# Statistics of the first two norms combined ahead of the last piece, and the last quad of a 3x3 convolution taken in another order

### What is the reference?

```python
out = relu(bn(conv1x1(x, w1) + b1, g1, be1))      # 512 -> 128 channels: "first norm"
out = relu(bn(conv3x3(out, w2) + b2, g2, be2))    # 128 -> 128: "second norm"
out = bn(conv1x1(out, w3) + b3, g3, be3)          # 128 -> 512
x = relu(x + softplus(residual_scale)[0] * out)
out = conv1x1(conv3x3(conv1x1(x)))                # second block, scalar biases
x = relu(out * rscale[0] + rbias[0] + x)
```

### What does the change do?

DVE's statistics of units 0 to 14 are merged ahead of the last unit, into `tail_stats[1:3]` as mean and variance times count, with the count in `tail_stats[0]`; the last unit's six numbers go behind them and the last bn_aggr reads 9 numbers, not 96. The square root takes eps as its bias. L815 moves to POOL, which does it ahead of clearing the padding. The last quad of the 3x3 runs its products in the order 2, 3, 0, 1; M2 is copied twice by ACT, M3 added by two DVE instructions, then -M0 completes the second unit and M1 the first one, each with its sum. Sums and squares of all but the last unit are added up ahead.

```diff
+        u0m_ready = sem("u0m_ready")           # with the others
 POOL
+            pool.wait_ge(u0h_ready, 2)
+            pool.wait_ge(stats_done, U - 1)
+            split_low(flat(wu0[1][:, 6:12, :]), flat(us0[:, :, :]), flat(wu0[0][:, 6:12, :])).then_inc(u0m_ready, 1)
             pool.wait_ge(conv1_done, U)
 ACT
             def square_root(n, w=1):
                 act.wait_ge(var_ready, n)
+                if n == 1:
+                    nc.scalar.activation(std[:, 0:1], mv[:, 1:2], ACT.Sqrt, bias=eps[:, 0:1]).then_inc(std_ready, 1)
+                    return
             def evacuate2(q):
+                bank = 4 * (q % 2)
+                if q == Q - 1:
+                    act.wait_ge(conv2_done, 4 * q + 1)
+                    nc.scalar.activation(y[:, q, N:NQ], ps[:, bank + 2, 0:N], ACT.Copy, scale=0.5)
+                    nc.scalar.activation(y[:, q, 0:N], ps[:, bank + 2, 0:N], ACT.Copy, scale=0.5).then_inc(y2a_ready, 1)
+                    return
-            def square2_last(k):
-                act.wait_ge(*((y2e_ready, Q) if k == 0 else (y2_ready, Q)))
+            def square2_last(i, k):
+                act.wait_ge(*((y2e_ready, 1) if i == 0 else (y2_ready, Q)))
-            square2_last(0)
-            square2_last(1)
+            square2_last(0, 1)
+            square2_last(1, 0)
 DVE
+            nc.vector.memset(eps[:, :], EPS)
+            nc.vector.memset(tail_stats[:, 0:1], float((U - 1) * N))
-            for u in range(U - 3, U - 1):
-                gather1(u)
+            gather1(U - 3)
...
-            dve.wait_ge(u0h_ready, 2)
+            dve.wait_ge(u0h_ready, 1)
...
+            gather1(U - 2)
+            dve.wait_ge(stats_done, U - 1)
+            chain(nc.vector.bn_aggr(tail_stats[:, 1:3], stats[:, :, :].rearrange("p g s -> p (g s)")))
+            nc.vector.tensor_scalar(tail_stats[:, 2:3], tail_stats[:, 2:3], float((U - 1) * N), None, ALU.mult)
             dve.wait_ge(conv1_done, U)
-            nc.vector.bn_stats(stats[:, U - 1, :], ps[:, XS - 1, 0:N]).then_inc(stats_done, 1)
+            nc.vector.bn_stats(tail_stats[:, 3:9], ps[:, XS - 1, 0:N]).then_inc(stats_done, 1)
-                chain(nc.vector.bn_aggr(mv[:, :], stats[:, :, :].rearrange("p g s -> p (g s)")))
-                nc.vector.tensor_scalar(var_eps[:, 0:1], mv[:, 1:2], EPS, None, ALU.add).then_inc(var_ready, 1)
+                nc.vector.bn_aggr(mv[:, :], tail_stats[:, :]).then_inc(var_ready, 1)
+                dve.wait_ge(var_ready, n)
+                nc.vector.tensor_scalar(var_eps[:, 0:1], mv[:, 1:2], EPS, None, ALU.add)
+            def y2_mix(q):
+                dve.wait_ge(conv2_done, 4 * q + 2)
+                dve.wait_ge(y2a_ready, q + 1)
+                m = ps[:, 4 * (q % 2) + 3, 0:N]
+                nc.vector.scalar_tensor_tensor(y[:, q, N:NQ], m, -0.5, y[:, q, N:NQ], ALU.mult, ALU.add)
+                nc.vector.scalar_tensor_tensor(y[:, q, 0:N], m, 0.5, y[:, q, 0:N], ALU.mult, ALU.add).then_inc(y2b_ready, 1)
+            def y2_unit(q, k):
+                dve.wait_ge(conv2_done, 4 * q + 4 - k)
+                dve.wait_ge(y2b_ready, q + 1)
+                part = slice(k * N, k * N + N)
+                nc.vector.scalar_tensor_tensor(y[:, q, part], ps[:, 4 * (q % 2) + 1 - k, 0:N], -1.0 if k else 1.0, y[:, q, part], ALU.mult, ALU.add,
+                                               accum_out=sum2s[:, 2 * q + 1 - k:2 * q + 2 - k]).then_inc(y2e_ready if k else y2_ready, 1)
-            nc.vector.tensor_tensor(flat(wu0[1][:, 6:12, :]), flat(us0[:, :, :]), flat(wu0[0][:, 6:12, :]).bitcast(F32), ALU.subtract).then_inc(u0l_ready, 1)
-                y2_sum(q)
+                if q < Q - 1:
+                    y2_sum(q)
-            y2_last(Q - 1)
+            y2_mix(Q - 1)
+            y2_unit(Q - 1, 1)
+            dve.wait_ge(y2e_ready, 1)
+            chain(nc.vector.reduce_sum(total2[:, 0:1], sum2s[:, 0:U - 1], AXIS.X))
+            dve.wait_ge(square_ready, Q - 1)
+            chain(nc.vector.reduce_sum(total2[:, 1:2], square2s[:, 0:Q - 1], AXIS.X))
+            chain(nc.vector.tensor_scalar(total2[:, 1:2], total2[:, 1:2], 1.0 / COUNT, None, ALU.mult))
+            y2_unit(Q - 1, 0)
             dve.wait_ge(y2_ready, Q)
-            chain(nc.vector.reduce_sum(total2[:, 0:1], sum2s[:, :], AXIS.X))
-            chain(nc.vector.tensor_scalar(mean2[:, 0:1], total2[:, 0:1], 1.0 / COUNT, None, ALU.mult))
-            nc.vector.tensor_tensor(mean2[:, 1:2], mean2[:, 0:1], mean2[:, 0:1], ALU.mult)
+            chain(nc.vector.tensor_scalar(mean2[:, 0:1], sum2s[:, U - 1:U], total2[:, 0:1], 1.0 / COUNT, ALU.add, ALU.mult))
+            chain(nc.vector.scalar_tensor_tensor(rest2[:, 0:1], mean2[:, 0:1], mean2[:, 0:1], total2[:, 1:2], ALU.mult, ALU.subtract))
+            dve.wait_ge(square_ready, Q)
+            nc.vector.scalar_tensor_tensor(rest2[:, 1:2], square2s[:, Q - 1:Q], 1.0 / COUNT, rest2[:, 0:1], ALU.mult, ALU.subtract)
             (mean_off, mean_ready as before)
             dve.wait_ge(square_ready, Q + 1)
-            chain(nc.vector.reduce_sum(total2[:, 1:2], square2s[:, :], AXIS.X))
-            chain(nc.vector.scalar_tensor_tensor(var_eps[:, 0:1], total2[:, 1:2], 1.0 / COUNT, mean2[:, 1:2], ALU.mult, ALU.subtract))
+            chain(nc.vector.scalar_tensor_tensor(var_eps[:, 0:1], square2s[:, Q:Q + 1], 1.0 / COUNT, rest2[:, 1:2], ALU.mult, ALU.add))
 PE
-                    pe.wait_ge(u0l_ready, 2)
+                    pe.wait_ge(u0m_ready, 1)
-                for k in range(4):
+                for k in range(4) if q < Q - 1 else (2, 3, 0, 1):
                     pe.wait_ge(v0l_ready, 2 * (q - 1) + k // 2 + 1)
```

More of the change, by code:

```diff
@@ L135, in build @@
         par, scal = small("par", NPAR), small("scal", NSC)
-        stats = small("stats", U, 6)
+        stats, tail_stats = small("stats", U - 1, 6), small("tail_stats", 9)
         sum2s, square2s = small("sum2s", U), small("square2s", Q + 1)
-        total2, mean2 = small("total2", 2), small("mean2", 2)
+        total2, mean2, rest2 = small("total2", 2), small("mean2", 1), small("rest2", 2)
         mv = small("mv", 2)
+        eps = small("eps", 1)
         scale1, shift1, scale2, shift2 = (small(n, 1) for n in ("scale1", "shift1", "scale2", "shift2"))
@@ L167, in build @@
         dve_done, pool_done = sem("dve_done"), sem("pool_done")
-        w1h_ready, w1l_ready, us0_ready, u0h_ready, u0l_ready = (
-            sem(n) for n in ("w1h_ready", "w1l_ready", "us0_ready", "u0h_ready", "u0l_ready"))
+        w1h_ready, w1l_ready, us0_ready, u0h_ready, u0l_ready, u0m_ready = (
+            sem(n) for n in ("w1h_ready", "w1l_ready", "us0_ready", "u0h_ready", "u0l_ready", "u0m_ready"))
         wch_ready, wcl_ready, wdh_ready, wah_ready, wb_ready = (
@@ L442, in evacuate2 @@
             def evacuate2(q):
+                bank = 4 * (q % 2)
[4 more added lines that the diff above has]
+                    return
                 act.wait_ge(conv2_done, 4 * q + 2)
-                bank = 4 * (q % 2)
                 nc.scalar.activation(y[:, q, N:NQ], ps[:, bank, 0:N], ACT.Copy, scale=-1.0)
@@ L453, in square2 @@
                 nc.scalar.activation(squares[:, :], y[:, q, :], ACT.Square, accum_out=square2s[:, q:q + 1]).then_inc(square_ready, 1)
-            def square2_last(k):
-                act.wait_ge(*((y2e_ready, Q) if k == 0 else (y2_ready, Q)))
+            def square2_last(i, k):
+                act.wait_ge(*((y2e_ready, 1) if i == 0 else (y2_ready, Q)))
                 act.wait_ge(square_ready, Q - 1)
                 part = slice(k * N, k * N + N)
-                nc.scalar.activation(squares[:, part], y[:, Q - 1, part], ACT.Square, accum_out=square2s[:, Q - 1 + k:Q + k]).then_inc(square_ready, 1)
+                nc.scalar.activation(squares[:, part], y[:, Q - 1, part], ACT.Square, accum_out=square2s[:, Q - 1 + i:Q + i]).then_inc(square_ready, 1)
             act.wait_ge(pad_ready, 2)
@@ L797, in y2_last @@
                 nc.vector.scalar_tensor_tensor(y[:, q, 0:N], m, 0.5, y[:, q, 0:N], ALU.mult, ALU.add,
-                                               accum_out=sum2s[:, 2 * q:2 * q + 1]).then_inc(y2e_ready, 1)
+                                               accum_out=sum2s[:, 2 * q:2 * q + 1])
                 nc.vector.scalar_tensor_tensor(y[:, q, N:NQ], m, -0.5, y[:, q, N:NQ], ALU.mult, ALU.add,
@@ L1146, in _ @@
             for q in range(1, Q):
-                for k in range(4):
+                for k in range(4) if q < Q - 1 else (2, 3, 0, 1):
                     pe.wait_ge(v0l_ready, 2 * (q - 1) + k // 2 + 1)
-                    if k == 0 and q > 1:
+                    if q > 1 and k == (0 if q < Q - 1 else 2):
                         pe.wait_ge(y2_ready, q - 1)
```

### What did one profiled run look like?

One profiled execution on the slowest core, in us unless ns is written; L12 is line 12 of the kernel. 1 busy time (PEld: TensorE's weight loads), 2 busy tenths in 40 slices (PEclk: granted clock), 3 DMA queues, 4 the chain that ended last, 5 costly groups with the idle time before them and its releaser, 6 DMA issues.

```text
span 281.8 us, 3922 instructions
## 1 busy us (share of the span) xinstructions
PE 269.6 (96%) x1482; PEld 249.7 (89%) x1482; DVE 235.8 (84%) x373; ACT 195.9 (70%) x266; POOL 30.8 (11%) x32
## 2 busy tenths in 40 slices
PE   7999999999999988999999999999999999999990
PEld 3588886899999957968898999999999999999990
DVE  1497887999999568789899799797997997979592
ACT  3487763689868649659795855976958939383683
POOL 0000001000000029918000202002002000000000
PEclk9999999999999999999999999999999999999998
DMA  7999904000000010000000000040050040523187
GB/s 247 410 426 422 422 21 178 22 0 2 0 0 0 2 38 0 2 0 1 2 0 0 0 2 0 3 199 28 2 228 0 28 202 0 228 101 130 57 343 286
DMA packets 6818, 28.44 MB, mean 101 GB/s; under 512 B 912, under 2 KB 3472, under 8 KB 5904
## 3 DMA queue, kind: packets, MB, share of 16 engines
q1 hardware_dynamic: 6512, 27.79, 24.7%
q10 hardware_dynamic: 288, 0.40, 0.4%
HBM read 15.35 MB, written 12.85 MB: 100 GB/s over the span
## 4 chain that ended last, share of the span: by engine, by line
PE 84%; DVE 8%; ACT 4%; DMA 1%; issue 1%; ACTq 0%; SPq 0%; DVEq 0%
PE ps L1120 32%; PE ps L1106 20%; PE ps L1109 10%; PE ps L1087 8%; PE ps L1078 6%; PE ps L1191 4%; ACT x L607 2%; PE ps L1174 2%; PE ps L1168 2%; DMA x<-x_dram 1%; DVE vl L804 1%; DVE x L961 1%; DVE x L919 1%; ACT at L524 0%; PE ps L1220 0%
## 5 line engine op out<-in xcount | busy, mean ns | idle before, releaser
L562 ACT ACTIVATE x<-x,shift 128x784 f32<-128x784 f32 x32 | 30.1, 948 | 12.7 <-DVE x L919 12.4
L919 DVE SCALAR_TENSOR_TENSOR x<-ps,scale,x 128x784 f32<-128x784 f32 x32 | 32.6, 1029 | 1.0 <-PE ps L1109 0.8
L924 DVE TENSOR_TENSOR xl<-x,xh 128x784 fp32r<-128x784 f32 x28 | 26.8, 994 | 7.8 <-ACT xh L569 7.8
L1120 PE MATMUL ps<-vh,wu0h 128*128 128x364 f32 (+1 forms) x96 | 32.2, 336 | 0.9 <-ACT vh L468 0.7
L1120 PE MATMUL ps<-vh,wu0l 128*128 128x364 f32 (+1 forms) x96 | 32.0, 333 | 0.0
L1120 PE MATMUL ps<-vh,wu1l 128*128 128x364 f32 (+1 forms) x96 | 32.0, 333 | 0.0
L1120 PE MATMUL ps<-vh,wu1h 128*128 128x364 f32 (+1 forms) x96 | 31.9, 333 | 0.0
L961 DVE SCALAR_TENSOR_TENSOR x<-ps,scal,x 128x784 f32<-128x784 f32 x31 | 31.4, 1026 | 0.0
L1120 PE MATMUL ps<-vl,wu0h 128*128 128x364 f32 (+1 forms) x96 | 30.8, 334 | 0.0
L569 ACT ACTIVATE xh<-x 128x1568 fp32r<-128x1568 f32 x14 | 21.1, 1509 | 2.5 <-PE ps L1109 2.4
L1120 PE MATMUL ps<-vl,wu1h 128*128 128x364 f32 (+1 forms) x96 | 21.6, 333 | 0.0
(11 more groups left out here) (203 smaller groups left out, 700.6 us busy)
## 6 DMA issues: line engine op xcount, KB each, us to landing
x<-x_dram SPq DMA_DIRECT2D x15, 784.0 KB, 7.7
out_dram<-x SPq DMA_DIRECT2D x6, 1568.0 KB, 5.2
out_dram<-x SPq DMA_DIRECT2D x7, 392.0 KB, 3.7
raw<-w_dram SPq DMA_DIRECT2D x1, 1088.0 KB, 5.1
raw<-w_dram SPq DMA_DIRECT2D x1, 576.0 KB, 8.6
raw<-w_dram SPq DMA_DIRECT2D x2, 256.0 KB, 3.1
x<-x_dram ACTq DMA_DIRECT2D x2, 196.0 KB, 4.0
x<-x_dram SPq DMA_DIRECT2D x2, 196.0 KB, 4.1
```

What stands on the lines that cost most here:

```text
L562: nc.scalar.activation(x_quad(q, c), x_quad(q, c), ACT.Relu, bias=shift3[:, c:c + 1]).then_inc(x1_ready, 1)
L919: nc.vector.scalar_tensor_tensor(x_quad(q, c), ps[:, bank:bank + 2, 0:N], scale3[:, c:c + 1], x_quad(q, c), ALU.mult, ALU.add).then_inc(s_ ...
L924: nc.vector.tensor_tensor(pair(xl[:, c, :]), x_quad(q, c), pair(xh[:, c, :]).bitcast(F32), ALU.subtract).then_inc(xl_ready, 1)
L1120: return nc.tensor.matmul(by_row(ps[:, bank, 0:N])[:, :, a:RW - b], wu[part][:, TILE[k] + dw, :], by_row(v[:, k, :])[:, :, b:RW - a], star ...
```

### How fast was the old version?

| what | us |
|---|---|
| three runs: 282.18, 282.97, 284.28; median | 282.97 |
| the profiled execution, its own time | 283.54 |
| span of that execution in the profile | 281.8 |

### What was predicted before the run?

PE was taken to bound the kernel, with gains in serial pieces ahead of its stretches: first norm 0.24, 3x3 0.55, second norm 0.6, together 1.4 us off the 282.97 median, giving 281.6 us; 8 in 10 for 280.5 to 282.9.

### What happened to the run time?

The kernel now needs 0.63% less time.

The changed kernel takes 281.59 us (median of 12 runs, 280.58 to 282.39), the kernel before 283.41 in 12 runs beside it (282.18 to 284.47): ratio 0.9937, 95% interval 0.9919 to 0.9955, so 1.3 to 2.3 us less, 1.8 at the middle. The forecast was 281.6 and 1.4 us less. The profiled execution has a span of 280.5 us; before, 281.8.

The account below looks back on a forecast made before the run.

Parts of the forecast that it names:

- The merge of 9 numbers: First norm: the last merge reads 9 numbers instead of 96 and takes 0.25 us, not 0.59, saving 0.34 us.
- my two ends: First norm's merge: cheap end, shortest DVE instruction of 0.15 us, saves 0.44; dear end, bn_stats' rate per number, saves 0.13.
- The affine select holding gr: First norm: gr, with two SBUF operands, falls inside POOL's affine select and is held, costing 0.10 us (bounds 0 and 0.29).
- The first quad: 3x3, first quad: with L815 off DVE's queue, PE's stall ahead of quad 1 goes, 0.51 us gained.
- Quad 4: 3x3: PE's stall of 0.24 us ahead of quad 4 shrinks to about 0.1, 0.14 us gained.
- Quad 7: 3x3, last quad: order 2, 3, 0, 1 needs both low halves first; 0.1 us lost, up to 0.96 possible.
- The second norm: After the 3x3's last product: one unit remains instead of two and six small instructions instead of seven, 0.6 us gained.
- The pause: Second norm: DVE's unexplained 0.43 us standstill between the square root's signal and gr was kept in the forecast.
- my rival with it: Rival: the second norm's pause and the small losses go too, giving 280.8 to 281.1 us; chance 0.22.
- given back at quad 7: Rival: DVE paces the 3x3 and the new order returns its gain; stage gives 0 to 0.1, 282.1 us; chance 0.13.
- The multiplication: Rival, first norm: POOL's subtraction holds the merged variance's multiplication, delaying the last bn_stats by 0.9, 282.4 us; chance 0.07.
- The late POOL: Rival, first norm: POOL's subtraction starts late and holds the mean offset; 1.4 us later, 283.2 us in all; chance 0.05.

Follow-up runs that it names:

- e_merge_only: The kernel before with the first norm's part of the change alone (early merge, last merge over 9 numbers, eps as bias): 282.19 us, ratio 0.9961.
- e_old_tail: The changed kernel with the last quad's order and the second norm put back as in the kernel before: 282.05 us, ratio 0.9948.

### Why was the prediction right?

It was right in the time and in what the parts do; the sum of 1.4 stands against 1.8 in the runs and 1.91 by stages. Step by step:

- *The merge of 9 numbers*: 0.25 was taken, 0.20 measured; saving 0.39 for 0.34, seen alone in e_merge_only. Of my two ends the cheap one was near: 96, 90 and 9 numbers take 0.587, 0.56 and 0.196 us, 4.5 ns a number on top of 0.155, where the dear end went by bn_stats' 1.45. The other merge and the multiplication were free, with 0.39 of idle time left ahead of the last bn_stats.
- *The affine select holding gr*, minus 0.10: the step that failed. `gr` started in the midst of it in three kernels and took its usual 0.22. The rule that I leaned on holds for POOL's two-operand subtraction (1.06 us of hold), and so here the measurement differs from what the Trainium skill's "SBUF — State Buffer", section "Who interferes with whom", states of GpSimd instructions that read SBUF: the affine select reads it too. The measurement decides, and this term is nothing: with the merge's 0.39 the first norm gave 0.38, not 0.24.
- *The first quad*: 0.51 expected, and quad 1's second matmul comes 0.50 nearer to the 3x3's first (6.40 for 6.91). *Quad 4*: 0.14 expected, and 0.13 came (its second matmul at 25.01 for 25.65), with the rest of the stall, 0.11, where it was said to stay. *Quad 7*: 0.1 expected lost, 0.04 to 0.05 was.
- *The second norm*: 0.58 worked out (from 102.32 for an end that the same text has at 102.30), 0.60 measured, and e_old_tail shows that all of it belongs to this part. The unit starts 0.06 later behind the last matmul (0.42 for 0.36), which I had at nothing; the other kernels with the old tail have 0.36 or 0.37 and all with the new one 0.42, so it is this part's price. PE's useless matmuls, put at 103.87, follow the last product and end at 103.20 now; with the pause gone as well, the turns at 103.31 come right behind them.
- *The pause*: kept at 0.43, though the text gave it a way to go. It went, and gave 0.37. That is the larger part of what the sum missed, and my rival with it (280.8 to 281.1) had the gain better: 1.9 less than 282.97 is 281.1. That the forecast of 281.6 met 281.59 so closely is luck: the gain was 0.4 short (1.4 for 1.8), and the base as much too low (282.97 in 3 runs, where 12 have a median of 283.41), and the two cancel.
- *The rivals*: no more than 0.05 of the 3x3's gain was given back at quad 7, with DVE 0.67 later too. The multiplication wasn't held: L749, one operand of one number, took 0.15 in the midst of POOL's subtraction. The late POOL works as described: I had 1.4 for it, with 0.25 from the affine select, and it costs 1.05 without that. It was avoided by starting at 44.09, though that is 0.16 behind bn_stats' end, where I had put 0.05; the mean offset, at 46.09, came only 0.18 behind POOL's end at 45.91.

### What carries over to other kernels?

Behind a global statistic, count only the instructions behind the last piece and ask of each whether it could be fed all but that piece earlier; a merge costs by the numbers it reads. Read serial pieces by the distance between two starts in the trace: such distances repeat to 0.02 or 0.03 us here, where whole times need a dozen runs for half a microsecond. When work goes to GpSimd, look at which small two-operand DVE instructions fall beside it: even one of a single number can wait until GpSimd's instruction ends. When a serial piece gets shorter, look at what fills the other engine's wait: PE's matmuls of no use left 1.04 us ahead of the turn before, and leave none now.

### What was not expected of the hardware?

- A pause of 0.41 to 0.43 us of DVE ahead of one instruction, which repeats in the same program and went when a single memset was put at the start of DVE's instructions, 100 us earlier. Its cause stays open.
- POOL's affine select of 128 x 128 didn't hold DVE's two-operand instructions (0.22 and 0.21 beside it, as usual), while its subtraction held one of a single number for 1.06 us.
- bn_aggr took 4.5 ns for each number it read, on top of 0.155 us (9, 90 and 96 numbers); bn_stats took 0.57 us for 392, 1.45 ns each with its fixed part in.
